# A four-layer kernel on eight cores: scans begun between mixtures, constants loaded once, and a new order in the grouped-query attention

## The chip, the cores and the metric

The kernel runs on the 8 cores of one Trainium2 chip, one program with different data on each. The time is that of the slowest core in device microseconds, the median of three runs. Cores 2b and 2b + 1 compute the same batch b up to the end of the second layer's keys and values; each then keeps its own half of the 512 tokens (256 tokens) for queries and output. No core speaks to another.

## The reference

Four layers follow one another; `x` is (4, 512, 512), `ctx_2048` is (4, 1024, 512) in fp32.

```python
# layer 0 (time mix, then channel mix), per head of 16 channels, 32 heads
xa = ln(x);  sx = shift(xa) - xa
t = tanh((xa + sx * maa_x) @ maa_w1)               # five mixtures w, k, v, r, g
x_f = xa + sx * (maa_f + t_f @ maa_w2[f])
w = exp(-exp(time_decay + tanh(xw @ decay_w1) @ decay_w2))
r, k, v = xr @ Wr.T, xk @ Wk.T, xv @ Wv.T;  g = silu(xg @ Wg.T)
s_new = k v^T + w * s;  out = r . (faaaa * k v^T + s)     # scan over 512 tokens
x = x + (groupnorm(y) * gn_w + gn_b) * g @ Wo.T
xc = ln(x);  x = x + sigmoid(xr2 @ fWr.T) * (relu(xk2 @ fWk.T) ** 2 @ fWv.T)
# layer 1: queries from x, keys and values from [ctx, x]; softmax; out projection; then
y = attn @ out_w + out_b + x;  x = gelu(rmsnorm(y) @ mlp_w1 + b1) @ mlp_w2 + b2 + x
# layer 2: 32 query heads, 8 key heads of 16 over ctx; softmax; Wo; + x; layer norm
# layer 3: attention over layer-normed ctx with 16 heads; x + tanh(gate) * out
```

## The kernel before, in words

The program is a row of six stages, each a block with its own buffers and semaphores, closed by a barrier of all engines (`give_back`, line 93): `time_mix`, `channel_mix`, `attention` a1, `mlp`, `attention` a2 (grouped-query), `attention` a3. P is 128 partitions, C is 512 channels in CT = 4 channel tiles, T is 512 tokens in TT = 4 token tiles. Every engine's instructions stand in the order in which the code writes them; there is no scheduler, and engines meet at semaphores only. A ring (`place.ring`) hands PSUM banks round in the order of a list, so a name's bank is free once the name four places earlier was read.

**Time mix.** After the layer norm the rows are turned (transposed), mixtures are made in the order v, w, k, r, g (`MIX_ORDER`): TensorE makes each (line 437), VectorE shifts it (line 605) and GpSimd adds the input (line 300); for r VectorE does both (lines 596 and 600). Then come NS = 64 steps, 16 for each channel tile. In a step TensorE spreads v of eight heads over 128 partitions from bf16 stacks (`spread_v`, line 503), VectorE multiplies by k (`update`, line 615) and runs the scan over all tokens (`scan`, line 625, an instruction of TENSOR_TENSOR_SCAN), GpSimd multiplies the history by r (line 315), and TensorE gathers four such products into the bank yacc (`gather_batch`, line 514). ScalarE puts the state ahead of each history (`put_s0`, line 376). `GATHER_LAG` is how many steps after a spread the gather stands in TensorE's order, NH the number of history buffers. Beside the steps stand, by `beside(ct, m)`, the projections of v, k and r for the next channel tile, the cutting of v in three bf16 parts with two corrections on TensorE (`leave`, line 460), twelve DMAs that stack those parts (line 289, on the SP queue), and the group norm of the tile before: `own_token` (VectorE, which reads yacc), `centred`, `square`, `variances`, `deviation`, `scale` and `gate`. The first gather of a channel tile waits until `own_token` of the tile before has read yacc. `output` then multiplies by Wo for 4 x 4 tiles, the first three in the banks of the last three scans.

**Channel mix.** Layer norm statistics, four turns, projections with fWk, fWr and fWv; the inputs of a1 are loaded behind them.

**Attention.** a1 has 32 softmax units, a2 64, a3 32. Queries and keys are projected, cut into a high and a low part (`cut_parts`) and stacked by GpSimd's DMAs (`stack_k`, `stack_q`): scores are made of these four pairs in one float32r matmul. Values are projected on TensorE; of them some items, `v_late`, stand after the first scores (one of two in a2). The order of projections is the list `in_order`, and `prefetch` are loads of the next stage's inputs, which SP issues behind this stage's own `late` loads.

```python
cut = k_items + q_items
in_order = k_items[:-4] + hq_items[:2] + k_items[-4:-2] + hq_items[2:] + k_items[-2:] + q_items
v_late = {0: v_items[-1:]} if GQA else {0: v_items[-4:-2], 1: v_items[-2:-1], 2: v_items[-1:]}
```

**MLP.** Root-mean-square norm (two squares with their sums on ScalarE, line 1562), turns, 16 x 4 matmuls with w1 and gelu, 2 x 16 with w2; the inputs of a2 and ctx for a3 are loaded behind the weights. The identity matrix `ident`, which the transposes use, is loaded anew by each stage, with the stage's columns.

## Time and profile before

| what | us |
|---|---|
| median of the three runs | 898.14 |
| lowest and highest run | 892.39, 992.07 |
| the profiled execution | 891.33 |
| its span, slowest core (core 2) | 889.5 |
| span of all cores | 879.4 to 889.5 |
| TensorE, VectorE, ScalarE, GpSimd busy in the span | 785.1, 540.5, 385.8, 194.5 |

The page of a profile is one execution on the slowest core. The span runs from its first instruction to its last, and the execution's own time has 1.8 us more around it. Busy times are sums over stages with different limits, so a stage's own wait counts. In a timeline a row is start, duration, engine, line, operation, output and inputs, the count of merged instructions, and in brackets the idle time of the engine before it with what ended it. "x_all<-in_x" is a tile and what it is made of; tm, cm, a1x, mlp, a2x and a3x are the stages. The six stages begin near 0, 213, 268, 481, 550 and 735 us.

### The profile page before, as it was taken

Reading aid. Unit: us, or ns where it says so; the run is one execution under the profiler, and the core shown is the slowest. Engines: PE = TensorE matmul, PEld = TensorE weight load, DVE = VectorE, ACT = ScalarE, POOL = GpSimd, SP = SyncE. Lnnn points to the kernel's source line nnn. Section 1 sums busy time; section 2 is a strip of 40 time slices with the busy share of each in tenths; the row PEclk is TensorE's granted clock in tenths of the full one; section 3 lists DMA queues with packets and bytes.
Section 4 is the critical chain, followed back from the end, with each engine's and each line's share of the span. In section 5 each row is a group of like instructions: output and inputs, shape, how many; then the busy total and the mean of one; then the engine's idle time right before and its main releaser. Section 6 shows DMA issues by size and latency. Waiting matters only on the chain. (4 is left out here: it accounts for less than half of the span.)

```text
span 889.5 us, 11980 instructions; the slowest of 8 cores (879.4 to 889.5 us)
## 1 busy us (share of the span) xinstructions
PE 785.1 (88%) x4276; PEld 427.0 (48%) x4280; DVE 540.5 (61%) x1026; ACT 385.8 (43%) x708; POOL 194.5 (22%) x259
## 2 busy tenths in 40 slices
PE   4996897776999999999995999669999989998997
PEld 2342232223444454566662764446666645545663
DVE  4349898884433432688861004439999946427882
ACT  3122143223201120498882310229899943215882
POOL 0536675650000030121100000611130000102310
PEclk9999899868999999999998899969999999999999
DMA  8300000002902061376701981930230001235640
GB/s 238 118 17 18 0 18 19 0 0 69 314 4 94 1 136 31 66 150 134 149 2 41 321 295 36 257 82 13 37 49 2 1 1 55 57 62 118 140 99 24
DMA packets 20249, 72.68 MB, mean 82 GB/s; under 512 B 6528, under 2 KB 9728, under 8 KB 14432
## 3 DMA queue, kind: packets, MB, share of 16 engines
q0 software_dynamic: 6656, 29.37, 16.5%
q1 hardware_dynamic: 13536, 42.55, 15.6%
q8 instruction: 35, 0.57, 0.3%
q14 instruction: 22, 0.18, 0.1%
HBM read 40.45 MB, written 0.52 MB: 46 GB/s over the span
## 5 line engine op out<-in xcount | busy, mean ns | idle before, releaser
L1452 DVE CUSTOM_DVE_ANT_0 a2x_probs<-a2x_score,a2x_mask_add 128x1024 f32<-128x1024 f32 x64 | 78.0, 1219 | 18.4 <-PE a2x_score L1277 16.7
L1169 ACT ACTIVATE a2x_probs<-a2x_probs,a2x_least 128x1024 f32<-128x1024 f32 x64 | 73.5, 1148 | 29.4 <-DVE a2x_least L1452 29.3
L625 DVE TENSOR_TENSOR_SCAN tm_hist<-tm_wT,tm_state_s,tm_vspread 128x512 f32<-128x512 f32 x64 | 81.4, 1272 | 0.0
L1291 PE MATMUL a2x_turn<-a_ident,a2x_probs 128*128 128x128 f32 x512 | 71.5, 282 | 1.0 <-ACT a_early L1028 0.7
L1291 PEld LDWEIGHTS a2x_turn<-a_ident,a2x_probs 128*128 128x128 f32 x512 | 55.5, 142 | 26.0 <-issue 24.0
L1169 ACT ACTIVATE a1x_probs<-a1x_probs,a1x_least 128x1536 f32<-128x1536 f32 x32 | 50.2, 1568 | 35.6 <-DVE a1x_least L1459 35.6
L1291 PE MATMUL a1x_turn<-a_ident,a1x_probs 128*128 128x128 f32 x384 | 59.7, 279 | 3.7 <-DVE a_early L1030 2.7
L1291 PEld LDWEIGHTS a1x_turn<-a_ident,a1x_probs 128*128 128x128 f32 x384 | 42.5, 140 | 26.1 <-issue 20.2
L615 DVE TENSOR_TENSOR tm_vspread<-tm_vspread,tm_kT 128x512 f32<-128x512 f32 x64 | 43.5, 680 | 12.4 <-PE tm_vspread L503 12.2
L1030 DVE COPY a_early<-a2x_turn 128x512 f32<-128x512 f32 x64 | 44.0, 687 | 5.5 <-PE a2x_turn L1291 5.5
L315 POOL TENSOR_TENSOR tm_sx<-tm_rT,tm_hist 128x512 f32<-128x512 f32 x32 | 40.9, 1280 | 26.8 <-DVE tm_hist L625 25.0
L1277 PE MATMUL a1x_score<-a1x_k_stack,a1x_q_stack 128*128 128x512 f32 x96 | 45.1, 480 | 1.3 <-DVE a1x_v L1436 1.0
L1028 ACT ACTIVATE a_early<-a1x_turn 128x512 f32<-128x512 f32 x64 | 38.0, 597 | 18.9 <-PE a1x_turn L1291 18.2
L1102 POOL DMA_DIRECT2D a1x_k_stack<-a1x_k_part x32 | 15.8, 508 | 136.6 <-PE a1x_score L1277 88.3
L1169 ACT ACTIVATE a3x_probs<-a3x_probs,a3x_least 128x1024 f32<-128x1024 f32 x32 | 36.5, 1142 | 21.0 <-DVE a3x_least L1452 21.0
L315 POOL TENSOR_TENSOR tm_xn<-tm_rT,tm_hist 128x512 f32<-128x512 f32 x32 | 41.4, 1295 | 18.6 <-DVE tm_hist L625 18.6
L1277 PE MATMUL a2x_score<-a2x_k_stack,a2x_q_stack 64*128 64x512 f32 x128 | 29.5, 464 | 16.8 <-DMA a2x_q_stack<-a2x_q_part 15.1
L1452 DVE CUSTOM_DVE_ANT_0 a3x_probs<-a3x_score,a3x_mask_add 128x1024 f32<-128x1024 f32 x32 | 39.1, 1223 | 8.0 <-PE a3x_score L1277 7.9
L503 PE MATMUL tm_vspread<-tm_vstack,tm_spread 96*128 96x512 bf16 x64 | 26.2, 415 | 19.7 <-DVE tm_hist L625 19.5
L1452 DVE CUSTOM_DVE_ANT_0 a1x_probs<-a1x_score,a1x_mask_add 128x512 f32<-128x512 f32 x64 | 41.4, 684 | 1.2 <-PE a1x_score L1277 1.2
L1028 ACT ACTIVATE a_early<-a2x_turn 128x512 f32<-128x512 f32 x64 | 38.1, 595 | 7.3 <-PE a2x_turn L1291 7.0
L1291 PE MATMUL a3x_turn<-a_ident,a3x_probs 128*128 128x128 f32 x256 | 39.5, 279 | 1.5 <-DVE a3x_v L1438 1.0
(297 smaller groups left out, 1487.3 us busy)
## 6 DMA issues: line engine op xcount, KB each, us to landing
a1x_k_stack<-a1x_k_part POOLq DMA_DIRECT2D x32, 384.0 KB, 7.0
mlp_w<-in_mlp_w SPq DMA_DIRECT2D x8, 1024.0 KB, 17.1
a3x_k_stack<-a3x_k_part POOLq DMA_DIRECT2D x32, 256.0 KB, 4.6
a_early<-in_ctxT SPq DMA_DIRECT2D x2, 2048.0 KB, 23.3
a_early<-in_a_wq SPq DMA_DIRECT2D x3, 1024.0 KB, 22.6
x_all<-in_a_wo SPq DMA_DIRECT2D x3, 1024.0 KB, 6.0
a_early<-in_a_wk SPq DMA_DIRECT2D x2, 1024.0 KB, 18.6
a_early<-in_a_wv SPq DMA_DIRECT2D x2, 1024.0 KB, 23.5
```

The costliest lines, as they stand in the source:

```text
L315: nc.gpsimd.tensor_tensor(rs[n % NR], rT[:, ct, :], hist[n % NH][:, 0:T], ALU.mult).then_inc(rs_ready, 1)
L503: nc.tensor.matmul(vspread_banks[n % NV][:], spread[0:96, jj, :], vstack[ct % 2][:, g, :], start=True, stop=True).then_inc(vspread_full[n ...
L615: nc.vector.tensor_tensor(vspread_banks[n % NV][:], vspread_banks[n % NV][:], kT[:, ct, :], ALU.mult).then_inc(kv_made, 1)
L625: nc.vector.tensor_tensor_scan(hist[n % NH][:, 1:T + 1], wT[:, ct, :], vspread_banks[n % NV][:], state_s[:, ct, j:j + 1], ALU.mult, ALU.ad ...
L1028: nc.scalar.activation(dst, src, ACT.Copy).then_inc(turn_p.frees((n, c)), 1)
L1030: nc.vector.tensor_copy(dst, src).then_inc(turn_p.frees((n, c)), 1)
L1102: pool.dma_start(k_stack[at % NKS][to:to + HD], k_part[part][rows:rows + HD, h:h + KW, :]).then_inc(k_stacked[at % NKS], DMA)
L1169: nc.scalar.activation(prob[n % NSM][:], prob[n % NSM][:], ACT.Exp, scale=-1.0, bias=least[:, n % NSM, at:at + 1], accum_out=den[:, n:n + ...
L1277: last = nc.tensor.matmul(score.bank((n, piece))[:, lo:lo + 512], q_stack[g % NSTACK][rows, h, qs], k_stack[at % NKS][rows, h % KW, ks], s ...
L1291: last = nc.tensor.transpose(turn_p.bank((n, c))[:, i * P:(i + 1) * P], prob[n % NSM][:, kt * P:(kt + 1) * P], ident[:])
L1452: nc.vector.tensor_tensor_reduce(out=prob[n % NSM][:, lo:hi], in0=score.bank((n, c))[:, 0:hi - lo], in1=add, scale=S_SCALE, scalar=3e38, o ...
```

## The change

Four things, in one edit.

*Time mix.* The steps begin earlier in each engine's order: TensorE writes the spread of step 0 ahead of the mixture of r, step 1 ahead of that of g, step 2 ahead of r's projection, and VectorE writes scans 0 to 2 between the shifts. r's mixture is added by GpSimd as the others. The state column is copied by GpSimd. NH goes from 4 to 6, `GATHER_LAG` from 7 to 8, `own_token` from step 5 to 4. In the first tile v, k, r of the next one begin at step 3 instead of 0, with corrections of v at 8 and 10. Channel tiles 0 and 1 of `output` for token tiles 0 and 1 are summed during the last tile (`early_sum`), kept by ScalarE and added by GpSimd. Statistics of x follow the last adds. Rows are turned by token tile, with a fourth bank.

*Constants.* `ident` and the columns of `channel_mix` and `mlp` are loaded in the time mix and kept.

*Squares of y.* a1 sums them on ScalarE as each tile is done, and its table of square roots is loaded at its last exponential.

*Grouped-query attention.* Queries are projected first, then keys, then all values; q's stacks are issued ahead of k's, and `prefetch` waits until the first key stack has landed.

```diff
-    NH, NR, NV = 4, 8, 3
-    GATHER_LAG = 7
+    NH, NR, NV = 6, 8, 3
+    GATHER_LAG = 8
...
+        FIRST_AT = {0: 3, 1: 0, 2: 0}
+        LEAVE_AT = {(ct, at + 5 + 2 * part): part for ct, at in FIRST_AT.items() for part in range(2)}
+        SUM_AT = {8: 0, 13: 1}
...
+            for dst, src in keep:
+                sp.dma_start(dst, src).then_inc(keep_loaded, DMA)
+            sp.wait_ge(keep_loaded, DMA * len(keep))
...
+            def put_s0(n):
+                ct, j, g, jj = step_of(n)
+                if n >= NH:
+                    pool.wait_ge(rs_ready, n - NH + 1)
+                nc.gpsimd.tensor_copy(hist[n % NH][:, 0:1], state_s[:, ct, j:j + 1]).then_inc(s0_put, 1)
+
+            def add_sum(tt):
+                pool.wait_ge(*work.drained(("sum", tt)))
+                nc.gpsimd.tensor_tensor(x_all[:, tt, :], product_sum[:, tt, :], x_all[:, tt, :], ALU.add
+                                        ).then_inc(sum_added, 1)
...
+                if n + 1 < NS:
+                    put_s0(n + 1)
                 pool.wait_ge(scan_done, n + 1)
...
+            nc.scalar.activation(eps_log[:], eps[:], ACT.Ln)
             square(CT - 1)
             deviation(CT - 1)
+            nc.scalar.activation(eps_root[:], eps[:], ACT.Sqrt)
...
                 spread_v(n)
+                if n == 0:
+                    mixing_of(3)
+                if n == 1:
+                    mixing_of(4)
+                if n == 2:
+                    project("r", 0)
...
-            output(0)
+            gather_batch(NS // NG_J - 2)
+            output(0, [3])
+            output(1, [3])
             gather_batch(NS // NG_J - 1)
-            output(1, [0])
+            output(2, [0])
             centred(CT - 1)
-            output(1, [1])
+            output(2, [1])
             variances(CT - 1)
-            output(1, [2, 3])
-            output(2)
+            output(0, [2])
+            output(1, [2])
+            output(2, [2, 3])
             output(3)
...
-                if ct and m == 5:
+                if ct and m == 4:
                     own_token(ct - 1)
...
+                dve.wait_ge(x_summed, tt + 1)
+                nc.vector.bn_stats(stats[:, tt, :], x_all[:, tt, :]).then_inc(x_step, 1)
...
-        cut = k_items + q_items
+        cut = q_items + k_items if GQA else k_items + q_items
...
+        if GQA:
+            in_order = hq_items + q_items + k_items
...
-        v_late = {0: v_items[-1:]} if GQA else {0: v_items[-4:-2], 1: v_items[-2:-1], 2: v_items[-1:]}
+        v_late = {} if GQA else {0: v_items[-4:-2], 1: v_items[-2:-1], 2: v_items[-1:]}
...
+            if GQA:
+                sp.wait_ge(k_stacked[0], DMA * NPAIR * NI)
             for dst, src, done in prefetch:
                 sp.dma_start(dst, src).then_inc(done, DMA)
...
+            if power is not None:
+                for tt in range(QT):
+                    act.wait_ge(y_done, tt + 1)
+                    nc.scalar.activation(prob[tt][:, 0:C], res[:, tt, :], ACT.Square, accum_out=power[:, tt:tt + 1])
...
-            for dst, src in small:
-                sp.dma_start(dst, src).then_inc(small_loaded, DMA)
             for i in range(NW):
                 sp.dma_start(w1[i][:], w["w1"][i]).then_inc(w1_loaded[i], DMA)
+            sp.dma_start(b2[:], across(w["b2"])).then_inc(b2_loaded, DMA)
```

VectorE's order around the first scans. Before, `tm_tmp` is a shift (x12 for v, w and k, x4 for g), `tm_vspread` an update and `tm_hist` a scan:

```order
L605 SCALAR_TENSOR_TENSOR tm_tmp<-tm_work,tm_columns,tm_sx 128x512 x12
L596 SCALAR_TENSOR_TENSOR tm_mixed_r<-tm_work,tm_columns,tm_sx 128x512
L600 TENSOR_TENSOR tm_mixed_r<-tm_mixed_r,tm_xaT 128x512
...
L605 SCALAR_TENSOR_TENSOR tm_tmp<-tm_work,tm_columns,tm_sx 128x512 x4
L615 TENSOR_TENSOR tm_vspread<-tm_vspread,tm_kT 128x512 x2
L625 SCALAR_TENSOR_TENSOR tm_hist<-tm_wT,tm_state_s,tm_vspread 128x512
```

After:

```order
L650 SCALAR_TENSOR_TENSOR tm_tmp<-tm_work,tm_columns,tm_sx 128x512 x12
L663 TENSOR_TENSOR tm_vspread<-tm_vspread,tm_kT 128x512
L650 SCALAR_TENSOR_TENSOR tm_tmp<-tm_work,tm_columns,tm_sx 128x512 x5
L663 TENSOR_TENSOR tm_vspread<-tm_vspread,tm_kT 128x512
L673 SCALAR_TENSOR_TENSOR tm_hist<-tm_wT,tm_state_s,tm_vspread 128x512
L650 SCALAR_TENSOR_TENSOR tm_tmp<-tm_work,tm_columns,tm_sx 128x512 x2
L663 TENSOR_TENSOR tm_vspread<-tm_vspread,tm_kT 128x512
L673 SCALAR_TENSOR_TENSOR tm_hist<-tm_wT,tm_state_s,tm_vspread 128x512
L650 SCALAR_TENSOR_TENSOR tm_tmp<-tm_work,tm_columns,tm_sx 128x512
```

The four pairs of r have become four shifts, and five, two and one of the eight shifts for r and g now stand ahead of, between and behind the first scans.

TensorE's order at the start of the grouped-query attention. Before, 128x512 from `a_early` are keys, 128x256 queries and 128x128 values:

```order
L1203 MATMUL a2x_turn<-a_ident,own 128x128 x8
L1234 MATMUL a2x_score<-a_early 128x512 x8
L1234 MATMUL a2x_score<-a2x_probs,a_early 128x256 x16
L1253 MATMUL a2x_score<-a_early 128x128 x16
L1277 MATMUL a2x_score<-a2x_k_stack,a2x_q_stack 128x512 x4
L1253 MATMUL a2x_turn<-a_early 128x128 x16
```

After:

```order
L1269 MATMUL a2x_turn<-ident,own 128x128 x8
L1300 MATMUL a2x_score<-a2x_probs,a_early 128x256 x16
L1300 MATMUL a2x_score<-a_early 128x512 x8
L1319 MATMUL a2x_score<-a_early 128x128 x32
L1343 MATMUL a2x_score<-a2x_k_stack,a2x_q_stack 128x512 x8
```

Queries stand ahead of keys, and the second half of the values ahead of the first scores.

GpSimd's order at the same place, before:

```order
L1120 MEMSET a2x_v 128x2048
L1102 DMA a2x_k_stack<-a2x_k_part 16x1024 x8
L1115 DMA a2x_q_stack<-a2x_q_part 16x1024 x8
L1130 TENSOR_TENSOR y<-own,a2x_o_bias 128x512 x2
L1102 DMA a2x_k_stack<-a2x_k_part 16x1024 x8
```

After:

```order
L1176 MEMSET a2x_v 128x2048
L1169 DMA a2x_q_stack<-a2x_q_part 16x1024 x8
L1156 DMA a2x_k_stack<-a2x_k_part 16x1024 x8
L1190 TENSOR_TENSOR y<-own,a2x_o_bias 128x512 x2
L1169 DMA a2x_q_stack<-a2x_q_part 16x1024 x8
```

The eight issues of q and the eight of k have changed places.

## Rows read from the trace of the kernel before

**Rows 1.** The page's head line, and busy time of each engine
```profile
span 889.5 us, 11980 instructions; the slowest of 8 cores (879.4 to 889.5 us)
...
PE 785.1 (88%) x4276; PEld 427.0 (48%) x4280; DVE 540.5 (61%) x1026; ACT 385.8 (43%) x708; POOL 194.5 (22%) x259
```

**Rows 2.** Stretches: us; PE, PEld, DVE, ACT, POOL busy; granted clock; DMA; GB/s
```profile
105.00:112.00 7.00, 6.00 (x18) 2.06 (x19) 4.37 (x6) 1.36 (x5) 2.15 (x2) 0.76 0.03 6
181.00:190.00 9.00, 5.94 (x14) 1.22 (x14) 7.54 (x9) 5.07 (x9) 5.38 (x5) 0.52 0.00 0
```

**Rows 3.** Timeline from third mixture to third scan: start, duration, instruction
```profile
47.56 3.54 SPq L289 DMA_DIRECT2D tm_vstack<-tm_vlow  x4
...
59.00 4.59 POOL L300 TENSOR_TENSOR tm_mixed_g<-tm_tmp,tm_xaT 128x512 f32<-128x512 f32 x4 [12.04 <-DVE tm_tmp L605]
...
66.11 1.27 DVE L625 TENSOR_TENSOR_SCAN tm_hist<-tm_wT,tm_state_s,tm_vspread 128x512 f32<-128x512 f32 x1
...
69.65 1.27 DVE L625 TENSOR_TENSOR_SCAN tm_hist<-tm_wT,tm_state_s,tm_vspread 128x512 f32<-128x512 f32 x1
```

**Rows 4.** Waits of VectorE from 64 to 197 us: total, times, longest
```profile
DVE tm_vspread L615 <- PE tm_vspread L503: 12.2, 6, 2.8
```

**Rows 5.** Timeline at the second channel tile's sixth scan
```profile
105.16 0.69 DVE L637 TENSOR_TENSOR tm_tanhd<-tm_yacc,tm_tanh 128x512 f32<-128x512 f32 x1
...
106.00 1.67 PE L514 MATMUL tm_yacc<-tm_xn,tm_gather 128*32 128x512 f32 x8 [2.78 <-POOL tm_sx L315]
...
110.24 0.70 DVE L615 TENSOR_TENSOR tm_vspread<-tm_vspread,tm_kT 128x512 f32<-128x512 f32 x1 [2.60 <-PE tm_vspread L503]
```

**Rows 6.** Timeline at the end of the time mix
```profile
195.86 1.69 POOL L315 TENSOR_TENSOR tm_sx<-tm_rT,tm_hist 128x512 f32<-128x512 f32 x1 [0.56 <-DVE tm_hist L625]
...
198.44 1.06 PE L514 MATMUL tm_yacc<-tm_sx,tm_gather 128*32 128x512 f32 x8
...
222.77 1.10 PE L756 MATMUL cm_work<-cm_xk,cm_fWk 128*128 128x512 f32 x2
```

**Rows 7.** Timeline at the start of the MLP
```profile
482.85 3.40 SPq L1546 DMA_DIRECT2D mlp_w<-in_mlp_w  x4
...
492.09 14.19 PE L1596 MATMUL mlp_work<-mlp_zT,mlp_w 128*128 128x256 f32 x57 [1.73 <-DMA mlp_w<-in_mlp_w]
```

**Rows 8.** Timeline at the start of the grouped-query attention
```profile
552.49 7.03 PE L1234 MATMUL a2x_score<-a_early 128*128 128x512 f32 x16
...
559.36 7.07 PE L1234 MATMUL a2x_score<-a2x_probs,a_early 128*128 128x256 f32 x32
...
562.00 3.87 POOL L1102 DMA_DIRECT2D a2x_k_stack<-a2x_k_part  x8 [9.48 <-DVE a2x_k_part L1406]
...
567.78 2.35 DVE L1419 TENSOR_TENSOR a2x_mask_add<-a2x_zero,a2x_mask_add 128x1024 f32<-128x1024 f32 x2
...
568.15 3.81 POOL L1115 DMA_DIRECT2D a2x_q_stack<-a2x_q_part  x8 [2.28 <-DVE a2x_q_part L1406]
...
585.08 1.22 PE L1277 MATMUL a2x_score<-a2x_k_stack,a2x_q_stack 64*128 64x512 f32 x4 [15.08 <-DMA a2x_q_stack<-a2x_q_part]
...
586.23 6.11 PE L1253 MATMUL a2x_turn<-a_early 128*128 128x128 f32 x32
...
598.21 1.21 DVE L1452 CUSTOM_DVE_ANT_0 a2x_probs<-a2x_score,a2x_mask_add 128x1024 f32<-128x1024 f32 x1
```

**Rows 9.** Tile of the key stacks, 600 to 700 us: its last line
```profile
DMA to landing us min/median/max: 2.1/2.6/2.8
```

**Rows 10.** DMA issues: count, KB each, median us to landing
```profile
cm_fWk<-in_cm_fWk SPq DMA_DIRECT2D x1, 1024.0 KB, 7.2
...
tm_vstack<-tm_vlow SPq DMA_DIRECT2D x16, 32.0 KB, 1.8
```

**Rows 11.** GpSimd: its first memset, and its products in the page's part 5
```profile
0.25 0.10 POOL L1696 MEMSET const-float32-0.0<- 128x1 f32 x1 [0.25 <-issue]
...
L315 POOL TENSOR_TENSOR tm_sx<-tm_rT,tm_hist 128x512 f32<-128x512 f32 x32 | 40.9, 1280 | 26.8 <-DVE tm_hist L625 25.0
```

329 lines of the change are left out of this document (175 added, 154 removed).

## The prediction

> **What bounds the kernel now.** I read the page first: the slowest core spans 889.5 us, and TensorE is busy for 785.1 us of it [rows 1]. That average hides the answer, so the next view was a table of stretches. In two stretches of the time mix TensorE's granted clock is 0.76 and 0.52 (it moves between 2.4 and 1.2 GHz), and VectorE is full in neither [rows 2]. The timeline of each seam between stages then shows four places where all engines wait for one thing.
>
> First, the scans. One step of the loop is an update and a scan on VectorE; the first and third scans stand 3.54 us apart, so a step takes 1.77 us [rows 3]. Scan 0 starts only at 66.11, after the mixtures of r and g, though what a scan needs (k, v, w) is there sooner. Inside the loop VectorE waits 12.2 us in six pieces for the spread of v [rows 4]. The pattern [rows 5]: `own_token` reads yacc until 105.85, TensorE has stood 2.78 us before it may gather the next channel tile, its following matmuls run slowly, and the spread queued behind them comes 2.60 us late. This happens once in each of three channel tiles (8.0 us); one more wait of 1.5 us stands in the slow stretch [rows 2], and the first two (2.8 us) are the loop's start.
>
> Second, the tail of the time mix: the last product follows the last scan at 195.86, and the channel mix's first projection starts at 222.77 [rows 6]. Third, the MLP: its first weights are issued at 482.85 and TensorE starts at 492.09, released by that DMA [rows 7]. Fourth, and largest, the grouped-query attention: k is projected first and q second, GpSimd issues k's stacks at 562.00 and q's at 568.15, and TensorE waits 15.08 us for them, until 585.08; then a late v projection of 6.11 us stands between the first scores and the rest, and the fourth unit's softmax pass starts at 598.21 [rows 8]. The a3 attention at the end is left alone.
>
> **The change part by part.** *Scans between mixtures.* The stacks of v are issued until 47.56 + 3.54 = 51.10 and land 1.8 later [rows 3, 10], at 52.9. A spread and an update (about 1.4 us) give 54.3. Then VectorE makes four shifts for r and one for g with two buffers, so from the third on each waits for a GpSimd add of 4.59/4 = 1.15 us [rows 3]: the fifth ends near 59.6. One update of 0.7, and scan 0 starts near 60.2, 5.9 us sooner. But two shifts, then one more, now stand between scans 0, 1 and 2; with the waits for GpSimd and for r's projection scan 2 ends at 67.1, against 69.65 + 1.27 = 70.92 [rows 3]. The gain is 3.8 us, not 5.9. GpSimd mixes r and g until about 66, so its first product ends near 67.4; with six hist buffers only scan 6 needs that (near 72.5), and five microseconds cover it.
>
> *v, k, r of the next tile begin at step 3 in the first tile.* The second correction of v then comes at step 10, v is parted near 78.2, twelve DMA issues at some 0.7 us take 8.4 and land 1.8 later: 88.4 plus the spread, where VectorE wants it at 67.1 + 12 x 1.77 = 88.3. A new wait of 0.7 us (0 to 3, if all issues are as slow as 3.54/4 = 0.89 [rows 3]).
>
> *own_token one step earlier, gather one step later.* The gather gets two steps, 3.5 us, where 2.78 were missing. I remove all three stalls and the fourth: 12.2 - 2.8 = 9.4 us.
>
> *The state column goes from ScalarE to GpSimd.* 64 copies of 128x1. A step on GpSimd is a product of 1.28 us [rows 11] with 0.49 us to spare in 1.77. The trace has no such copy: the nearest rows are a memset of 128x1 (0.10) and the product itself (1.28) [rows 11]. I take 0.15, nearer the same width; it is hidden up to about 0.4. 
>
> *Early sums of tiles 0 and 1, last tile.* Four matmuls and a copy go into steps 8 and 13, where TensorE has room. ScalarE's second copy now stands ahead of the deviation that `scale` waits for: -0.6 us. Loop in all: 3.8 - 0.7 + 9.4 - 0.6 = 11.9 us, bounds 6 and 14.
>
> *Tail.* The product ends at 195.86 + 1.69, the gather starts at 198.44 because eight output matmuls are ahead of it: 0.9 us go. Six instead of eight output matmuls follow: 0.4. Statistics of x stand behind each add instead of after the barrier, about even. Transposes by token tile on four banks: 0.7. Warm that is 2.0 us. But TensorE's last work ahead of the final gather (own key, a gather, two output matmuls) ends some 3.6 us after the spread that follows scan 60, the last product 7.8 us after it: 4.2 us without work, and matmuls ran slowly after 2.78 us without work [rows 5]; gather, output, centring and variance in sequence would then lose 2.5. I take 0.5 (-0.5 to 2). The Ln table loaded early saves nothing: the variance hides it.
>
> *MLP.* Two squares and a table load leave its start, but TensorE starts when w1 lands, 9.2 us after its issue [rows 7]. The block begins 0.8 later (the last square now closes the attention), w1 is issued first instead of fourth, and a weight so issued in the channel mix landed in 7.2 [rows 10]: 482.4 + 7.2 = 489.6, at best 2.5 us. I take 2.0 (0.4 to 2.5). Constants loaded once I cost at nothing beyond this.
>
> *Grouped-query attention.* q's projection starts near 553.1 instead of 559.36, so its stacks are issued near 562, as 568.15 - 559.36 = 8.8 [rows 8]. k follows from 560.2; from start to stack took 562.00 - 552.49 = 9.5 [rows 8], so 569.7, plus 3.87 for eight issues. The landing was 13.5 us while the prefetch ran (585.08 minus the last issue); with the prefetch held back I take 2.8, the slowest of the later groups [rows 9]: first scores near 576.0, 9.1 us sooner. TensorE projects all of v meanwhile (to 574.7), so of 598.21 - 585.08 = 13.1 us to the fourth unit 6.1 go, less 0.7 for slow matmuls after a short wait: 5.4. Together 14.5 us, bounds 7 and 16. The prefetch (3 MB) starts at 576 and has 160 us. A thing that speaks against this order: VectorE's two mask passes (2.35 us) now fall beside k's issues. In the trace they ran beside q's, and those eight took 3.81 us, the eight before 3.87 [rows 8]: no delay. The Trainium skill, "SBUF — State Buffer", section "SBUF: two separate sides", says that GpSimd cannot write its descriptors while a VectorE pass holds the port pair they share; by that rule the first scores would come up to 2.35 us later, and the row does not agree.
>
> **The sum.** 11.9 + 0.5 + 2.0 + 14.5 = 28.9. The profiled execution took 891.33, its span 889.5: 862.4. The runs shown have 892.39 and a median of 898.14, so that execution was a low one; I forecast 864.
>
> **The rivals.** *A: the stacks still land late.* Mask, wo and four broadcasts are issued ahead of them. For it: 13.5 us in this trace; against: those loads end before k's stacks begin. Seven of the 9.1 us stay lost: 871. *B: the loop gives back.* The stall moves to v's stacks or to TensorE's slow stretch and only half of 11.9 comes: 870. A and B together: 877. *C: slower than before.* The state copy costs as much as a product, 1.28 us [rows 11]; GpSimd's step is then 2.6 us instead of VectorE's 1.77, with 0.42 us of cover (0.49 less the lag behind the scan) 64 steps lose 64 x (1.28 - 0.42) = 55 us: 864 + 55 = 919. It decides from 0.87 us a copy, where 64 x (0.87 - 0.42) eats 28.9. Only the width speaks for it. *D: the mask passes block GpSimd's issues* for their whole length, 2.35 us: 866.4; the 3.81 [rows 8] speaks against it, the product of 1.69 beside VectorE's gate pass [rows 6] instead of 1.28 for it. *E: all terms at their good ends* (14, 2, 2.5, 16): 857 and the run's luck, 856.
>
> **How the numbers follow.** The forecast has 0.63, A 0.10, B 0.12, A with B 0.03, C 0.02, D 0.04, E 0.06. From 854 to 879 lies all but C, half of A with B and the tails I cannot name. A measurement of this kernel can tell about 2% from no change, 880 on the median: faster 0.92, within 0.06, slower 0.02.
>
> **What would show it.** Right: scan 0 near 60, no wait above 1 us for the spread in tiles 1 to 3, GpSimd's copy under 0.4 us, first grouped-query scores near 26 us after that stage's barrier and v's projection ahead of them. Wrong: GpSimd without gaps in the loop (C), TensorE waiting over 8 us for a stack (A), w1 still landing 9 us after issue, or a granted clock of 0.5 over the whole tail.

## The result, and the profile after

The changed kernel takes 871.11 us, median of six runs, against 895.26 for the kernel before in the same measurement; the ratio of the undisturbed runs is 0.9739, 95% interval 0.9704 to 0.9775. The forecast was 864 (854 to 879). Some executions of every kernel here run some per cent longer with the cores of one die at a lower clock; ratios leave them out, medians over all runs do not, so where two or more of an experiment's four or five executions were such, its profiled execution stands here in place of the median.

The page's head line and busy times of the slowest core after, which is now core 6 [rows 1]:

```profile
span 869.3 us, 11991 instructions; the slowest of 8 cores (859.6 to 869.3 us)
...
PE 782.0 (90%) x4276; PEld 428.1 (49%) x4280; DVE 538.3 (62%) x1025; ACT 379.1 (44%) x653; POOL 209.4 (24%) x330
```

TensorE is nearly as busy as before, in 20.2 us less. Two lines of the table of all cores show how far the slowest stands from the fastest; before, core 2 had 889.5 and core 1 had 879.4, so the cores lie ten microseconds apart in both kernels.

```profile
core 2: 859.6 us, clock 0.979
...
core 6: 869.3 us, clock 0.967
```

Core 2, on which every row ahead of the prediction was read, came down by 889.5 - 859.6 = 29.9 us. The table takes the start of each stage from the timelines; the last column is the difference of the two medians over the eight cores, stretch by stretch, so its rows do not add up to the last one exactly. The milestones are the end of the last scan, the first projection of the channel mix, the eps memset of a1, the first product with w1, the first transpose of a2, the first scores of a2 and the first transpose of a3.

| stretch | forecast | core 2 gains | median core gains |
|---|---|---|---|
| start to last scan | 11.9 | 12.6 | 9.0 |
| last scan to channel mix's first projection | 0.5 | 1.0 | 1.0 |
| from there to a1 | 0 | 0.0 | -1.4 |
| a1 and the MLP's start | 2.0 | 2.9 | 0.4 |
| MLP's products | 0 | -1.2 | -0.1 |
| a2 up to the first scores | 9.1 | 8.8 | 7.3 |
| a2 behind them | 5.4 | 6.3 | 4.9 |
| a3 | 0 | -0.5 | -0.4 |
| the span | 28.9 | 29.9 | 21.2 |

**The scans.** Unless a core is named, lines here are of core 6. VectorE's timeline in the changed kernel, scans 0 and 2, with the first wait for a spread between them [rows 3]:

```profile
60.17 1.27 DVE L673 TENSOR_TENSOR_SCAN tm_hist<-tm_wT,tm_state_s,tm_vspread 128x512 f32<-128x512 f32 x1
...
66.70 0.70 DVE L663 TENSOR_TENSOR tm_vspread<-tm_vspread,tm_kT 128x512 f32<-128x512 f32 x1 [1.53 <-PE tm_vspread L531]
67.31 1.27 DVE L673 TENSOR_TENSOR_SCAN tm_hist<-tm_wT,tm_state_s,tm_vspread 128x512 f32<-128x512 f32 x1
```

Scan 0 starts at 60.17 where 66.11 stood, scan 2 at 67.31 against 69.65: as expected part of the 5.9 us goes to the shifts in between, here with a wait of 1.53 that core 2 does not have (scan 2 at 65.4 there). The waits of VectorE from 60 to 196 us [rows 4]:

```profile
DVE tm_vspread L663 <- PE tm_vspread L531: 4.7, 3, 1.7
```

Three waits, 4.7 us, are left of six with 12.2: the one above, one of 1.51 ahead of scan 16, and one of 1.66 ahead of scan 56 in the last tile. What stands in front of the late spread in TensorE's order is, each time, a piece that some cores make at 2.4 GHz and others at 1.2. VectorE's update stands one step ahead of its scan, so these are the spreads of steps 3, 17 and 57. The projection of r ahead of the first, on core 2 and on core 6:

```profile
60.68 3.60 PE L481 MATMUL tm_work<-tm_mixed_r,tm_Wr 128*128 128x512 f32 x8
61.15 5.29 PE L481 MATMUL tm_work<-tm_mixed_r,tm_Wr 128*128 128x512 f32 x8
```

The gather ahead of the second, on the same two cores, and the gather ahead of the third (the early sum stands behind it), on core 0 and on core 6:

```profile
87.13 1.07 PE L544 MATMUL tm_yacc<-tm_xn,tm_gather 128*32 128x512 f32 x8
89.36 1.94 PE L544 MATMUL tm_yacc<-tm_xn,tm_gather 128*32 128x512 f32 x8
...
166.82 1.06 PE L544 MATMUL tm_yacc<-tm_xn,tm_gather 128*32 128x512 f32 x8
167.47 1.94 PE L544 MATMUL tm_yacc<-tm_xn,tm_gather 128*32 128x512 f32 x8
```

The granted clock over the first line of each pair is 1.00, over the second 0.67 in the projection and 0.50 in the gathers. It goes by core: where r's projection has 1.00 (cores 0, 2 and 3) the step to scan 2 takes 2.4 us, on the other five 3.8 to 4.1. Where the second gather has 1.00 (cores 2 and 3) the step to scan 16 takes 1.8 us, on the other six 3.0 to 4.3. Where the third has 1.00 (cores 0 and 7) the step to scan 56 takes 2.0 us, on the other six 3.5 to 3.6. TensorE's own wait for the stacks of v, ahead of the spread of step 16, is there on every core, 1.7 to 2.8 us; on core 2 it is 1.98 and VectorE does not wait. What decides which core falls to 1.2 GHz is not shown.

GpSimd in the loop, by lines:

```profile
L323 POOL COPY tm_hist<-tm_state_s 128x1 f32<-128x1 f32 x64 | 11.7, 184 | 0.0
```

The copy of a state column takes 184 ns.

**The stage ends.** The channel mix's first projection, and TensorE's stretch ahead of it (columns as in rows 2):

```profile
213.03 16.72 PE L810 MATMUL cm_work<-cm_xk,cm_fWk 128*128 128x512 f32 x32 [2.32 <-DMA cm_fWk<-in_cm_fWk]
```
```profile
206.00:212.50 6.50, 3.68 (x16) 3.28 (x16) 3.64 (x8) 2.68 (x6) 0.00 (x0) 0.50 0.79 185
```

It starts at 213.03 against 222.77 [rows 6], released by fWk, after a gap of 2.32 us; ahead of it the granted clock is 0.50, the 1.2 GHz level, and 32 products take 16.72 us (15.50 on cores 2 and 5). The end of a1 and the start of the MLP [rows 7]:

```profile
457.45 1.28 ACT L1235 ACT_TABLE_LOAD   x1
458.74 0.20 ACT L1235 ACTIVATE a1x_root_of_one<-a1x_root_of_one 128x1 f32<-128x1 f32 x1
458.85 0.37 ACT L1248 ACTIVATE a_early<-a1x_pv 128x256 f32<-128x256 f32 x1
459.11 1.08 ACT L1080 ACTIVATE a_early<-a1x_turn 128x512 f32<-128x512 f32 x2
459.27 1.07 PE L1374 MATMUL a1x_pv<-a_early,a1x_v 128*32 128x256 f32 x16 [1.37 <-ACT a_early L1248]
...
476.49 3.28 SPq L1605 DMA_DIRECT2D mlp_w<-in_mlp_w  x4
...
484.35 2.05 PE L1651 MATMUL mlp_work<-mlp_zT,mlp_w 128*128 128x256 f32 x4 [4.82 <-DMA mlp_w<-in_mlp_w]
```

The square root table is loaded where TensorE waits for a copy behind it: 1.37 us that I had not seen coming. w1 lands 7.9 us after its issue instead of 9.2.

**The grouped-query attention** [rows 8]:

```profile
545.72 8.83 PE L1300 MATMUL a2x_score<-a2x_probs,a_early 128*128 128x256 f32 x32 [0.72 <-DVE a2x_probs L1118]
...
554.39 7.03 PE L1300 MATMUL a2x_score<-a_early 128*128 128x512 f32 x16
...
556.29 3.87 POOL L1169 DMA_DIRECT2D a2x_q_stack<-a2x_q_part  x8 [11.26 <-DVE a2x_q_part L1472]
...
561.26 7.31 PE L1319 MATMUL a2x_score<-a_early 128*128 128x128 f32 x64
...
563.52 2.35 DVE L1485 TENSOR_TENSOR a2x_mask_add<-a2x_zero,a2x_mask_add 128x1024 f32<-128x1024 f32 x2
563.89 3.85 POOL L1156 DMA_DIRECT2D a2x_k_stack<-a2x_k_part  x8 [3.73 <-DVE a2x_k_part L1472]
...
570.31 0.73 PE L1343 MATMUL a2x_score<-a2x_k_stack,a2x_q_stack 64*128 64x512 f32 x4 [1.74 <-DMA a2x_k_stack<-a2x_k_part]
...
577.38 1.21 DVE L1518 CUSTOM_DVE_ANT_0 a2x_probs<-a2x_score,a2x_mask_add 128x1024 f32<-128x1024 f32 x1
```

The first scores stand 27.1 us behind the stage's first transpose (543.23), before it was 34.2, and the wait for the stacks is 1.74 us instead of 15.08. From there to the fourth unit's softmax pass it takes 7.07 us instead of 13.13. The projection of q takes 8.83 us here; its granted clock, and that of k's projection behind it (columns as in rows 2):

```profile
545.70:554.40 8.70, 8.68 (x33) 7.34 (x34) 2.55 (x6) 1.42 (x3) 0.00 (x0) 0.80 0.99 274
554.40:561.20 6.80, 6.80 (x17) 3.04 (x16) 2.24 (x4) 1.16 (x2) 3.87 (x8) 1.00 0.76 144
```

With a granted clock of 0.80 over it, part of q's projection ran at 1.2 GHz; k's has 1.00. On core 2 it takes 7.15, and there and on four more cores the first scores come 25.4 us behind the first transpose; the other three have 27.0 or 27.1.

### The profile page after: what moved, and what is told of

The parts are those of the page before. It is cut to its first block and busy times, and to the rows that moved or that the text cites. A ratio compares the mean times of both kernels' runs of the same rounds, so it can differ in the third digit from the quotient of the medians.

```text
span 869.3 us, 11991 instructions; the slowest of 8 cores (859.6 to 869.3 us)
## 1 busy us (share of the span) xinstructions
PE 782.0 (90%) x4276; PEld 428.1 (49%) x4280; DVE 538.3 (62%) x1025; ACT 379.1 (44%) x653; POOL 209.4 (24%) x330
## 5 line engine op out<-in xcount | busy, mean ns | idle before, releaser
L1229 ACT ACTIVATE a2x_probs<-a2x_probs,a2x_least 128x1024 f32<-128x1024 f32 x64 | 73.4, 1148 | 12.7 <-DVE a2x_least L1518 12.6
L1357 PE MATMUL a2x_turn<-ident,a2x_probs 128*128 128x128 f32 x512 | 72.2, 285 | 0.7 <-ACT a_early L1080 0.7
L1357 PEld LDWEIGHTS a2x_turn<-ident,a2x_probs 128*128 128x128 f32 x512 | 56.2, 143 | 25.8 <-issue 23.7
L1357 PE MATMUL a1x_turn<-ident,a1x_probs 128*128 128x128 f32 x384 | 59.7, 279 | 4.2 <-DVE a_early L1082 3.3
L1357 PEld LDWEIGHTS a1x_turn<-ident,a1x_probs 128*128 128x128 f32 x384 | 42.6, 140 | 26.6 <-issue 19.4
L1357 PE MATMUL a3x_turn<-ident,a3x_probs 128*128 128x128 f32 x256 | 39.5, 279 | 1.5 <-DVE a3x_v L1504 1.0
L1156 POOL DMA_DIRECT2D a3x_k_stack<-a3x_k_part x32 | 15.6, 500 | 90.1 <-PE a3x_score L1343 55.8
```

What stands on the lines that cost most here:

```text
L1156: pool.dma_start(k_stack[at % NKS][to:to + HD], k_part[part][rows:rows + HD, h:h + KW, :]).then_inc(k_stacked[at % NKS], DMA)
L1229: nc.scalar.activation(prob[n % NSM][:], prob[n % NSM][:], ACT.Exp, scale=-1.0, bias=least[:, n % NSM, at:at + 1], accum_out=den[:, n:n + ...
L1357: last = nc.tensor.transpose(turn_p.bank((n, c))[:, i * P:(i + 1) * P], prob[n % NSM][:, kt * P:(kt + 1) * P], ident[:])
```

## The experiments

Twelve kernels were run, each an edit of the changed kernel. Stage times are medians over the eight cores, so that a single core's luck does not decide. The kernel before was measured anew beside each group of experiments, with medians of 892.7 to 894.3 us, and a ratio compares within its group.

**1. The grouped-query attention put back.**

```diff
-        cut = q_items + k_items if GQA else k_items + q_items
+        cut = k_items + q_items
-        if GQA:
-            in_order = hq_items + q_items + k_items
...
-        v_late = {} if GQA else {0: v_items[-4:-2], 1: v_items[-2:-1], 2: v_items[-1:]}
+        v_late = {0: v_items[-1:]} if GQA else {0: v_items[-4:-2], 1: v_items[-2:-1], 2: v_items[-1:]}
-                    stack_q(g)
-                    stack_k(g)
+                stack_k(stacks * g)
+                stack_q(g)
-                sp.wait_ge(k_stacked[0], DMA * NPAIR * NI)
```

> The changed kernel with the grouped-query attention put back whole (keys projected first, stacks of k issued first, half of v behind the first scores, the next inputs loaded without waiting); all else stays changed. My theory: in the trace of the changed kernel this stage is 11.9 us shorter than before (medians over the cores), 7 of them ahead of the first scores and 6 ahead of the fourth unit's softmax pass; all of that comes back and nothing else moves: 871 + 12 = 883 us, first scores about 34 us after the stage's barrier instead of 27. Rival (the stage gained because the ones before it end in another state, so its order is not what counts): under 4 us come back, 871 to 875 us.

Measured: 887.11 us in the median, 881.09 the lowest; ratio to before 0.9876 (0.9748 to 1.0005), an interval that reaches no change, so the stage is the evidence. From a2's first transpose to a3's it takes 180.9 us, in the changed kernel 169.5, in the kernel before 181.4; the first scores come after 32.0 us instead of 25.4. So 11.4 us come back and the rival, under 4 us, falls.

**2. The order kept, the loads not held back.**

```diff
-            if GQA:
-                sp.wait_ge(k_stacked[0], DMA * NPAIR * NI)
```

> Only the wait of the next stage's loads for the first key stack is taken out; the new order stays. Theory A (the 13.5 us landing of before was the loads' doing, so the hold is most of the gain): the key stack, issued 20 to 24 us after the barrier, lands 8 to 10 us after its last issue instead of 2.6, the first scores come 33 to 35 us after the barrier, and the time is 871 + 6 = 877 us or more. Theory B (the order did it): the stack lands within 4 us of its last issue and the time is 871 to 873 us.

Measured: the profiled execution took 878.17 us, ratio 0.9811 (0.9713 to 0.9908). The timeline of its slowest core at the first key stack:

```profile
552.62 1.93 SPq L1135 DMA_DIRECT2D a_early<-in_a_wv  x1
...
563.66 3.81 POOL L1154 DMA_DIRECT2D a2x_k_stack<-a2x_k_part  x8 [3.73 <-DVE a2x_k_part L1470]
...
577.87 1.22 PE L1341 MATMUL a2x_score<-a2x_k_stack,a2x_q_stack 64*128 64x512 f32 x4 [9.54 <-DMA a2x_k_stack<-a2x_k_part]
```

The loads of the next stage are issued up to 554.55. The stacks are issued as in the changed kernel, but TensorE waits 9.54 us for them: 10.4 us from the end of the last issue (567.47) to the scores, where the changed kernel has 2.6 (567.74 to 570.31). First scores come after 32.8 us in the median, on the cores after 27.8 to 35.0, as the last key stack lands 3.6 to 12.6 us behind its issue; the stage takes 176.9: the hold is worth 7.4 us of the stage's 12.0. Without it the first scores come no sooner than in the kernel before (32.8 there too), and what is left, 4.9 us, lies behind them, where v's late projection stood: 149.0 us in the kernel before, 144.1 here. The loads of the next stage stand on SP's queue and the stacks on GpSimd's, and still delay them. The Trainium skill, "DMA: Bandwidth & Descriptors", section "Queues, rings and completion order", says that each DMA engine takes turns between the queues that have work for it; by that rule a stack behind three loads of 1 MB waits for their packets, and the trace agrees.

**3. Keys first, both stacks awaited.**

```diff
-        cut = q_items + k_items if GQA else k_items + q_items
+        cut = k_items + q_items
-        if GQA:
-            in_order = hq_items + q_items + k_items
...
-                    stack_q(g)
-                    stack_k(g)
+                stack_k(stacks * g)
+                stack_q(g)
                 sp.wait_ge(k_stacked[0], DMA * NPAIR * NI)
+                sp.wait_ge(q_stacked[0], DMA * NPAIR * NI)
```

> Keys are projected and stacked first as before, queries second; the next inputs wait for both first stacks, and all of v stands ahead of the first scores as in the changed kernel. Theory (order of q and k costs nothing by itself, what counts is the last stack's landing and where v stands): q's projection starts 8.5 us after the barrier and its last stack is issued at about 21, lands at 24 to 25 us, when v's projection ends; first scores 25 us after the barrier, not later than the 27.1 of the changed kernel, since the engine is warm when it projects q: 869 to 871 us. Rival (q first is worth something itself, since its stacks land behind k's projection): first scores 29 us or more after the barrier, 873 us or more.

Measured: 868.79 us, ratio 0.9691 (0.9596 to 0.9786). Its slowest core:

```profile
547.38 7.03 PE L1294 MATMUL a2x_score<-a_early 128*128 128x512 f32 x16
...
554.25 7.07 PE L1294 MATMUL a2x_score<-a2x_probs,a_early 128*128 128x256 f32 x32
...
569.64 0.73 PE L1337 MATMUL a2x_score<-a2x_k_stack,a2x_q_stack 64*128 64x512 f32 x4 [1.17 <-DVE a2x_v L1494]
```

First scores after 23.8 to 23.9 us on every core, 1.5 sooner than the changed kernel's median, and the wait in front of them is now for a copy of v, not for a stack. The stage takes 167.7 us against 169.5. So q first is worth nothing with the loads held back, and without (experiments 1 and 2: first scores after 32.0 with k first, 32.8 with q first) nothing either: it costs 1.8 us here. With q first k's stacks, the last to be issued, land behind v's projection, and on three cores q's projection is the slow one. And with k first, what stands behind the first scores still takes 143.8 us, so that the 4.9 us there are owed to v's place, and neither to the order of q and k nor, by experiment 2, to the hold.

**4. The stalls put back.**

```diff
-    GATHER_LAG = 8
+    GATHER_LAG = 7
-                if ct and m == 4:
+                if ct and m == 5:
                     own_token(ct - 1)
-            gather_batch(NS // NG_J - 2)
```

> The gather stands 7 steps behind the spread instead of 8 and the reading of yacc at step 5 instead of 4, as before; six history buffers and all else stay changed. Theory (one step each is what removed the stall at the sixth scan of channel tiles 1 to 3): a wait of 2.5 to 2.9 us for the spread comes back in each of three tiles, last scan 8 to 9 us later, 871 + 8 = 879 us. Rival (the two more history buffers removed it): at most 2 us come back, 871 to 873 us.

Measured: 876.82 us, ratio 0.9787 (0.9691 to 0.9883). VectorE's waits from 66 to 197 us:

```profile
DVE tm_vspread L662 <- PE tm_vspread L531: 11.3, 6, 3.2
```

The steps from scan 22, 38 and 54 to the next take 5.1, 5.1 and 4.6 us again, as before (4.5, 4.5 and 4.6), and the last scan ends 8.2 us later (194.6 against 186.4). The theory held: history buffers alone do not remove the stall. Which of the two steps does, the gather's or `own_token`'s, was not separated. The same trace bears on the two other waits of the loop. With the gather one step sooner in TensorE's order it stands neither between the spreads of steps 16 and 17 nor right ahead of the early sum. The step to scan 16 takes 1.8 us on all eight cores, though TensorE still waits for the stacks there (0.82 us on core 0), and that to scan 56 takes 2.0 to 2.1 though the gather runs at 1.2 GHz; in their place the step to scan 7 takes 4.0 us on five cores.

**5. The early scans undone.**

```diff
+            mixing_of(3)
+            mixing_of(4)
+            project("r", 0)
...
-            update(0)
-            for ct in range(CT):
-                shift(3, ct)
-            shift(4, 0)
+            for f in (3, 4):
+                for ct in range(CT):
+                    shift(f, ct)
+            update(0)
...
-                if n == 0:
-                    shift(4, 1)
-                    shift(4, 2)
-                if n == 1:
-                    shift(4, 3)
```

> Only the early scans are undone: TensorE makes all mixtures of r and g and r's projection ahead of the first spread, VectorE all eight shifts ahead of the first update; GpSimd still adds r's mixture. Theory (moving two thirds of the shifts behind the first scans won some 3 us, not the 5.5 by which scan 0 came sooner): scan 0 at 66 to 68 instead of 60.4, third scan 3 to 4 us later than in the changed kernel, last scan 3 us later, 874 us. Rival (the early start is eaten by the later arrival of v's stacks at scan 16): last scan at most 1 us later, 871 to 872 us.

Measured: 872.52 us, ratio 0.9779 (0.9761 to 0.9797). Scan 0 starts at 65.3, scan 2 at 68.8 (67.3 in the changed kernel), scan 16 at 95.1 (93.5), the last scan ends at 187.8 (186.4). Between the two: 5 us at scan 0 are 1.5 at scan 2 and 1.4 at the end. The late stacks take none of it away, as both kernels wait for them. The mechanism held, its size was half of what I gave it. On five cores of the changed kernel r's projection, which this kernel makes ahead of the first spread with a granted clock of 1.00 on all eight, runs at 1.2 GHz in part and the third scan waits some 1.5 us behind it.

**6. The table of square roots loaded behind the last copies of a1.**

```diff
-                if n == NU + 1 and power is not None:
-                    act.wait_ge(one_set, 1)
-                    nc.scalar.activation(root_of_one[:], root_of_one[:], ACT.Sqrt)
...
             if power is not None:
+                act.wait_ge(one_set, 1)
+                nc.scalar.activation(root_of_one[:], root_of_one[:], ACT.Sqrt)
                 for tt in range(QT):
```

> In a1 the load of the square root table, which the changed kernel puts right behind the last exponential, is put behind the last copies, where ScalarE waits for y anyway. Theory (there it stands in front of the last copies of pv and turned probabilities, and TensorE waits 1.4 us for one of them): a1 ends 1.3 to 1.5 us sooner, 869.6 us. Rival (ScalarE is not on the path there): a1 keeps its length within 0.3 us and the time stays at 871 us.

Measured: the profiled execution took 867.89 us, ratio 0.9729 (0.9709 to 0.9750). From a1's last softmax pass to the first issue of the MLP it takes 22.0 us in the kernel before; 24.2 on three cores and 25.4 or 25.5 on five in the changed kernel; 22.8 on all eight here. The load now lies under TensorE's output products:

```profile
463.80 5.42 PE L1411 MATMUL a1x_turn<-x_all,a1x_oT 128*128 128x512 f32 x12
...
464.61 1.28 ACT L1252 ACT_TABLE_LOAD   x1
```

So the load cost 1.4 us, or 2.7 where something was added. Core 0 of the changed kernel is one of the five; the rows answer to those of core 6 above:

```profile
453.38 1.28 ACT L1235 ACT_TABLE_LOAD   x1
...
455.20 1.86 PE L1374 MATMUL a1x_pv<-a_early,a1x_v 128*32 128x256 f32 x16 [1.37 <-ACT a_early L1248]
456.99 2.62 PE L1357 MATMUL a1x_turn<-ident,a1x_probs 128*128 128x128 f32 x12
```
```profile
455.20:458.80 3.60, 3.60 (x24) 2.15 (x24) 0.65 (x2) 0.93 (x2) 0.00 (x0) 0.53 0.00 0
```

The wait is 1.37 in both, but here the 16 products behind it take 1.86 instead of 1.07 us and the transposes after them are slow too; on all five cores these products take 1.84 to 1.93, on the three 1.07. The Trainium skill, "ScalarE: Activation LUTs", section "What ACT_TABLE_LOAD costs", gives 1283 ns for the load and 1380 for a drain, 2.66 in all. The trace has the 1.28 and no drain: the next activation starts 1.29 and 1.30 after the load's start on the two cores. So that five cores lose 2.7 has its rows on TensorE, where the granted clock is 0.53 from 455.20 to 458.80 us, and not on ScalarE. The other 0.74 us (22.0 to 22.8) are the squares.

**7. Four copies of the state column instead of one.**

```diff
+                for i in range(3):
+                    nc.gpsimd.tensor_copy(spare[:, 3 * n + i:3 * n + i + 1], state_s[:, ct, j:j + 1])
                 nc.gpsimd.tensor_copy(hist[n % NH][:, 0:1], state_s[:, ct, j:j + 1]).then_inc(s0_put, 1)
```

> GpSimd copies each state column three more times, into spare columns of their own, so a step takes it 1.28 + 4 x 0.18 = 2.0 us instead of 1.46; nothing else differs. Theory (one copy of 0.18 is hidden because 0.37 us are left behind it in VectorE's 1.77; four are not): GpSimd becomes the bound, its 64 steps, four products r k and one sum take about 135 us from 66 on, the last product ends 10 to 15 us later, 871 + 12 = 883 us. Rival A (GpSimd has idle time enough beside own_token and the other pieces of VectorE's work): under 3 us, 874. Rival B (each instruction costs more than its record, as semaphores and issue): over 20 us, 891 or more.

Measured: the profiled execution took 873.9 us, no ratio; the median of the cores' spans is 867.0 against 864.8 of the changed kernel. My theory was wrong and rival A right. GpSimd near the loop's end:

```profile
186.51 1.27 POOL L345 TENSOR_TENSOR tm_sx<-tm_rT,tm_hist 128x512 f32<-128x512 f32 x1
187.72 0.42 POOL L325 COPY tm_spare<-tm_state_s 128x1 f32<-128x1 f32 x3
188.07 0.19 POOL L326 COPY tm_hist<-tm_state_s 128x1 f32<-128x1 f32 x1
188.21 1.27 POOL L345 TENSOR_TENSOR tm_sx<-tm_rT,tm_hist 128x512 f32<-128x512 f32 x1
```

Copies in a row overlap: three take 0.42, and a step with four takes 188.21 - 186.51 = 1.70 us, not 2.0, still under VectorE's 1.77. The last scan ends 0.6 us later and from it to the channel mix it takes 3.1 more, as the last products come late. So the loop's cover for the copy was real, and the rival of the forecast that had it cost 1.28 us was far off.

**8. The first early sum two steps sooner.**

```diff
-        SUM_AT = {8: 0, 13: 1}
+        SUM_AT = {6: 0, 13: 1}
```

> The first early sum stands at step 6 of the last channel tile instead of step 8, where a gather of 1.9 us stands in front of it. Theory (gather and four output matmuls in a row delay the next spread by 1.66 us, and that is the one wait over 1 us that is left in the last tile): the step from scan 55 to 56 takes 1.8 to 2.0 us instead of 3.6, the last scan comes 1.5 us sooner, 869.5 us. Rival (the delay only moves to another step, as TensorE has no more room at step 6): last scan unchanged within 0.4 us.

Measured: 870.36 us, ratio 0.9747 (0.9727 to 0.9766). The step from scan 55 to 56 takes 1.8 us instead of 3.6, but the step from scan 62 to 63 takes 2.6; from scan 48 to the last it is 29.5 instead of 30.4 us, and the tail gets 0.4 longer. Half of each answer: the wait went, half of it came back later. The slow stretch has moved to the second sum: on core 1 the gather ahead of it takes 1.94 us and the sum 2.40, at a granted clock of 0.50 and 0.79, where the changed kernel has 1.06 and 1.88.

**9. The next tile's projections from step 2.**

```diff
-        FIRST_AT = {0: 3, 1: 0, 2: 0}
+        FIRST_AT = {0: 2, 1: 0, 2: 0}
```

> In the first channel tile v, k and r of the next one begin at step 2 instead of 3, and the corrections of v stand at steps 7 and 9 instead of 8 and 10. Theory (the wait of 1 to 3 us ahead of scan 16, median 1.4 over the cores in the changed kernel, is the late stacking of v, so it shrinks by one step): from the third scan to scan 16 it takes 24.8 to 25 us in nearly all cores instead of 24.8 to 27.8, the last scan comes up to 1.2 us sooner, 870 us. Rival (what varies is the landing of the twelve loads that stack v, not when they are issued): the spread over the cores stays and the last scan moves less than 0.4 us.

Measured: the profiled execution took 870.94 us, ratio 0.9757 (0.9734 to 0.9781): no gain. From the third scan to scan 16 three cores take 24.8 us and five still 25.6 to 26.3 (changed kernel: two with 24.8, six with 26.0 to 27.8). The median falls by 0.4 us. The stacks did land sooner, 19.7 to 20.0 us behind the third scan instead of 21.0 to 22.1, and at most part of the wait went with it, so theory and rival both miss its cause. As above, the three cores without the wait have the granted clock at 1.00 there, and on the five that have it the gather takes 1.94 us. The earlier projections also cost something: the step to the third scan grows from 2.4 us to 3.0 to 3.2 where the clock is 1.00, and from 3.8 or 4.1 to 4.9 where it is not.

**10. fWk loaded in the time mix.**

```diff
+            sp.wait_ge(*work.filled(("k", CT - 1)))
+            sp.dma_start(shared[:], fWk_in).then_inc(fWk_loaded, DMA)
...
-        own, y = sbuf("own", QT), sbuf("y", QT)
+        own, y = shared[:, 0:QT, :], shared[:, QT:CT, :]
```

> The channel mix's fWk is loaded during the time mix, into the place of Wk when that is no longer read (own and y take that place later); the rest stays as changed. Theory (the channel mix now starts when fWk lands, TensorE waits 2.3 us for it and runs its next 8 products at half clock): the first projection starts 1.5 to 2.3 us sooner and, with the gap gone, takes 15.5 instead of 16.7 us; a1 starts 2 to 3 us sooner, 868.5 us. Rival (the shifts of the input end at the same time and the clock stays low): under 0.7 us, 870.5.

Measured: 869.90 us, ratio 0.9737 (0.9720 to 0.9754). The theory falls. Core 4, the channel mix's first projection:

```profile
213.30 0.75 DVE L841 SCALAR_TENSOR_TENSOR cm_xk<-cm_sx,cm_columns,cm_xcT 128x512 f32<-128x512 f32 x1
...
214.20 6.10 PE L814 MATMUL cm_work<-cm_xk,shared 128*128 128x512 f32 x7 [1.84 <-DVE cm_xk L841]
```

The DMA is gone from the wait and VectorE's xk has taken its place: the first projection stands 6.8 us behind the stage's eps memset in the median, as in the changed kernel, and the seven products still take 0.87 us each. In the changed kernel fWk was the later of the two on four cores only: the projection starts 0.15 us behind the first xk on four cores, as it does here on all eight, and 0.20 to 0.63 behind it on the other four.

**11. Three edits together** (those of 3, 6 and 10).

> Three edits together: the grouped-query attention with keys first and both first stacks awaited ahead of the next loads, the table of square roots loaded behind a1's last copies, and fWk loaded in the time mix. Theory (they lie in different stages and add up: 2.5, 1.4 and 2 to 2.5 us): 871 - 6 = 865 us, ratio to before 0.967. Rival (a barrier or a load between the stages takes one of them back): 867 us or more.

Measured: the profiled execution took 865.64 us, that of the kernel before in the same measurement 890.95; no interval. The cores' spans have a median of 859.4 against 864.8, 5.4 us less: 2.4 of it from a1's start to the first product with w1, 2.1 in a2, 1.2 in the loop, which no edit of this kernel touches. It is the fastest of all kernels here, and its gain lies in the stages of two of the three edits, those of 3 and 6. From the last scan to a1's start it gains nothing, so fWk adds nothing here either.

**12. No early sums.**

```diff
-        SUM_AT = {8: 0, 13: 1}
+        SUM_AT = {}
...
-                    first = 2 if tt < 2 else 0
+                    first = 0
```

> The early sums of two token tiles are left out: all four products of each output tile are made in the tail, as before the change; the rest stays. Theory (the sums cost the loop about 1.6 us at scan 56 and win the tail 1.5 to 2, so they are worth nothing): the last scan comes 1.5 us sooner, from there to the first projection of the channel mix it takes 1.5 to 2 us more, 871 us within 0.7. Rival (TensorE's output products are hidden behind the wait for the group norm in the tail, so the sums were a loss): 869.5 us.

Measured: 869.51 us, ratio 0.9731 (0.9714 to 0.9748). From scan 48 to the last it takes 28.6 us on all cores instead of 30.4 (28.8 on the two cores of the changed kernel whose clock is 1.00 there), from the last scan to the channel mix's first projection 27.9 instead of 26.0. What the sums win in the tail they lose in the loop. That is the theory's account; the time of 869.5 is the rival's number, but the cores of one execution lie 8.7 us apart and the two stretches cancel to 0.1, so the time does not tell the two apart.

## Why the prediction came out as it did

It said 864 and the time is 871; the direction and the stages held, and most mechanisms. What the working left out again and again is TensorE's clock: it priced the pieces behind short waits at 2.4 GHz (but for 0.7 us in the grouped-query attention and the tail), and on most cores they run at 1.2. Step by step:

- *Scans between mixtures, 3.8 us.* Scan 0 came near 60 as forecast. Scan 2 came 4.2 us sooner on core 2 and 2.1 on the median core; experiment 5 gives 1.4 for this part alone. The term had a wait for r's projection, but at full clock: it takes 3.60 us on three cores and some 5.3 on five, and there the spread behind it comes 1.5 us late.
- *v's stacks, -0.7 (0 to -3).* None on core 2, 1.3 on the median core: within its bounds, but not for its reason. TensorE waits for the stacks on all cores, and VectorE, in the changed kernel, only where the gather behind that wait then runs at 1.2 GHz. So the number is luck, and the sign of being right, "no wait above 1 us for the spread in tiles 1 to 3", failed here first.
- *own_token and the gather, 9.4.* The three stalls are gone, and tiles 1, 2 and 3 are 2.9, 2.9 and 2.3 us shorter, the last with a new wait in it; experiment 4 brings 8.2 back. The new wait, 1.66 us at scan 56 in tile 3, is the second miss of that sign. **The step that failed is the one on the early sums**, "where TensorE has room": it has, all but 0.2 us, on the two cores where the gather ahead of the sum takes 1.06 us, and not on the six where it runs at 1.2 GHz and takes up to 1.94. I gave the sums 0.6 us of cost; they cost 1.8 in the median (experiment 12).
- *The copy on GpSimd, 0.15, hidden.* It is 0.18 and hidden, four are nearly so (experiment 7). The rival at 919 us had 1.28, and even to eat the gain it needed 0.87.
- *Tail, 0.5.* 1.0 measured: from the last scan to the next stage 1.2 us more, with the statistics in it, and from there to the first projection 2.2 less. I had not seen that on most cores the first products of the channel mix then run at 1.2 GHz: 1.4 us in the median, none on core 2. In experiment 4 no core loses them; what decides it stays open. And the early sums are worth 1.9 us in this stretch (experiment 12), where I gave 0.4 for the shorter row of output products.
- *MLP, 2.0.* The MLP's own start won 3.4 us in the median, more than the 2.5 that I allowed, and nearly all of it was lost at the end of a1: 0.7 for the squares, which I had, and 1.4 or 2.7 for the table load, which I cost at nothing. That leaves 0.4 in the median.
- *Grouped-query attention, 14.5.* 15.1 on core 2, 12.0 on the median core. With the loads held back the last key stack lands 2.9 us behind its issue (2.8 taken, 13.5 before), and the first scores come after 25.4 us (25.1 taken) on five cores; on three the slow projection of q adds 1.7. That the mask passes would not delay k's issues held: 3.85 us for eight beside them. The rule of the Trainium skill, "SBUF — State Buffer", section "SBUF: two separate sides", weighed there for 2.35 us, was read too widely: the page ties the lock on descriptors to VectorE instructions in a two-port mode. That the mask passes are in such a mode no run here shows, so the 3.85 us do not speak against the rule itself. The account of the gain was wrong in one point: the working let q's earlier stacks carry a part, and the runs give the order of q and k nothing, the hold 7.4 us and v ahead of the scores 4.9.
- *The sum.* For core 2 the 28.9 became 29.9, and that agreement is luck. Before, core 2 was 3.5 us slower than the median core (889.5 against 886.0), with one of the longest landings (first scores after 34.2 us, median 32.8), which the change removes; I read these 3.5 us as the kernel's own. After, it is 5.2 us faster than the median core (859.6 against 864.8): its clock is 1.00 in r's projection, in the gather at step 16, behind the table load of a1 and in q's projection, and it loses nothing at the start of the channel mix. The median core gains 21.2. Of the 7.7 us that it lacks from the forecast (28.9 - 21.2) core 2's lateness before is 3.5, and the other 4.2 are costs that the sum did not have or had too small. The gain of the slowest core, 20.2, is near that of the median, but before and after it is not the same core: core 6, now the slowest, has the waits ahead of scans 2, 16 and 56 and the slow projection of q.

Rival A (stacks still late) did not happen, because of the hold; without it (experiment 2) it would have, with 7.4 us where the rival had 7.

Not tested alone: the six history buffers, the state column's move to GpSimd, the constants loaded once, and the turning by token tile.

## What to carry to other kernels

Work out terms on the slowest core if you like, but check each against the median over the cores before you add them up: a wait for a DMA that is 15 us on one core and 11 on another is not worth 15. When loads for a later stage and a small transfer that something waits for meet, try to hold the loads back; here that was worth 7.4 us, moving v's projection 4.9, and the order of q and k nothing. Do not price work behind a short wait at full clock alone: write the sum at both levels, as the same piece took 3.60 us on three cores and up to 5.29 on five. And a piece of work moved off one stage's start lands on another's end: look what waits behind it there, as the table load showed.

## What the runs showed of the hardware

- A wait of 1.37 us on TensorE cost 1.4 us on three cores and 2.7 on five, where the products behind it ran at 1.2 GHz (1.84 to 1.93 instead of 1.07 us for 16).
- The same instructions at the same place of the program find the granted clock at 1.00 on some cores and at 0.50 on others of one execution: eight gather matmuls took 1.07 us on core 2 and 1.94 on core 6, each just behind the wait for v's stacks (1.98 and 2.12 us).
- GpSimd's copies of 128x1 overlap: one takes 0.18 us by its row, three in a row 0.42.
- On the slowest core of each kernel the first scores come 2.6 us behind the end of the last key stack's issue when the stacks are alone, and 10.4 us beside three loads of 1 MB that SP had issued up to 554.55, 9 us ahead of the first of these stacks.
- w1 (first product behind its issue) landed after 5.0 to 5.4 us on four cores and 7.3 to 7.9 on the other four in the same execution; the reason stays open.
